# Stacking q and k through a DRAM scratch: one store and six loads in place of twelve transfers

## The diff under test

A stack step no longer moves each head by itself. It first stores the two chunks of `qkp` that belong to it, both parts (512 KB), in a scratch in DRAM, one slot per step of a batch. SP waits until that store has landed. Then it issues six loads, one for each of two groups and three roles; each takes one part of four heads (128 KB) to 32 partitions of `qs` or `ks`. `high` now waits for the store, not for the stack. Before the store there is a wait for the loads of the same slot in the batch before.

```diff
-            (s_lo, {"low": 1}), (s_stack[0], {"stack": (192, 0)}), (s_stack[1], {"stack": (0, 192)}),
+            (s_lo, {"low": 1}), (s_parts, {"stack": 16}), (s_stack[0], {"stack": (96, 0)}), (s_stack[1], {"stack": (0, 96)}),
...
                         after(sp, s_lo, "low", t, 2 * i + 1)
+                        after(sp, s_stack[i % 2], "stack", t - 1, i)
...
-                        for j in range(HG):
+                        sp.dma_start(qk_parts[i], qkp[:, :, src:src + 2, :]).then_inc(s_parts, 16)
+                        after(sp, s_parts, "stack", t, i)
+                        for o in range(2):
                             for r, role in enumerate(roles):
-                                sp.dma_start(m[r * D:(r + 1) * D, first:first + 2, j, :],
-                                             qkp[j * D:(j + 1) * D, 0 if role == "hi" else 1, src:src + 2, :]
-                                             ).then_inc(s_stack[i % 2], 16)
+                                heads = qk_parts[i, :, 0 if role == "hi" else 1, o].rearrange("(j d) s -> d j s", d=D)
+                                sp.dma_start(m[r * D:(r + 1) * D, first + o], heads).then_inc(s_stack[i % 2], 16)
...
-                            after(act, s_stack[half % 2], "stack", used, half)
+                            after(act, s_parts, "stack", used, half)
...
+    qk_parts = scratch("qk_parts", [C, P, 2, 2, S], F16)
```

More of the change, by code:

```diff
@@ L186, in attention_order, with attention_stage @@
     return [*OPENING, *(step for step in turns if step not in OPENING)]
-def attention_stage(nc, x, ctxT, attn_w, biases, rope, x1, xn2T, peak, ident):
+def attention_stage(nc, x, ctxT, attn_w, biases, rope, x1, xn2T, peak, ident, qk_parts):
     with ExitStack() as ctx:
@@ L252, in attention_stage @@
         s_sum, s_hi, s_lo = sem("rope_sum"), sem("hi"), sem("lo")
-        s_stack = [sem("k_stacked"), sem("q_stacked")]
+        s_parts, s_stack = sem("qk_parts_out"), [sem("k_stacked"), sem("q_stacked")]
         s_sfull, s_sread = sem("sc_full"), sem("sc_read")
@@ L1499, in block_program @@
         peak_x, ident = sb("peak_x", [P, ST], F32), sb("ident", [P, P], F32)
-        attention_stage(nc, x, ctxT, attn_w, [b_qkv[0], b_qkv[1], b_qkv[2], b_o], rope, x1, xn2T, peak_x, ident)
+        attention_stage(nc, x, ctxT, attn_w, [b_qkv[0], b_qkv[1], b_qkv[2], b_o], rope, x1, xn2T, peak_x, ident, qk_parts)
         ffn_stage(nc, wf, xn2T, x_int, g_raw, u_raw, w_down, x1, out, peak_x, ident)
```

## The program it belongs to

```python
q = proj(query, Wq, bq)          # [B, 16, 512, 32]
k = proj(key, Wk, bk)
q = q * cos + _rotate_half(q) * sin
k = k * cos + _rotate_half(k) * sin
scores = jnp.einsum('bhsd,bhtd->bhst', q, k) * scale
scores = jnp.where(causal[None, None], -jnp.inf, scores)
attn = jax.nn.softmax(scores, axis=-1)
out = jnp.einsum('bhst,bhtd->bhsd', attn, v)
```

## Where the time went without the edit

| what | value |
| --- | --- |
| median of 3 runs | 1697.01 us |
| the profiled execution: time, span | 1694.99 us, 1693.1 us |
| TensorE busy in the span | 1498.7 us (89%) |
| VectorE busy | 1264.9 us (75%) |
| ScalarE busy | 905.8 us (53%) |
| the stack's transfers: k, q | 192 and 192, 64 KB each, 2.0 us from issue to landing (median) |
| stores of x1 and loads of the residual | 256 KB each |

### One profiled run, no edit

How to read it: one execution, slowest core, us unless ns; L and a number is a source line. 1 busy time by engine, 2 the same in 40 slices (tenths; PEclk the granted TensorE clock), 3 DMA queues, 4 the chain that set the end, 5 groups by cost and what they waited for, 6 DMA issues and landing times.

```text
span 1693.1 us, 24224 instructions
## 1 busy us (share of the span) xinstructions
PE 1498.7 (89%) x9104; PEld 715.6 (42%) x9104; DVE 1264.9 (75%) x2335; ACT 905.8 (53%) x1192; POOL 215.2 (13%) x284
## 2 busy tenths in 40 slices
PE   4799999999999999974899999999999601999997
PEld 2244454554545454431444444444444200444443
DVE  4788999999999989863755556389998988454441
ACT  3355556565656555541333333399969987443340
POOL 3211232323333323122000000000000000000000
PEclk9799999999999999996899999999999855999999
DMA  5222223333333322223544553477752589253442
GB/s 192 81 64 71 78 87 99 103 88 113 88 100 92 100 69 74 84 89 144 211 153 160 212 190 135 174 280 291 287 199 118 190 320 364 81 211 137 161 162 93
DMA packets 96389, 251.69 MB, mean 149 GB/s; under 512 B 13328, under 2 KB 38160, under 8 KB 92816
## 3 DMA queue, kind: packets, MB, share of 16 engines
q1 hardware_dynamic: 96272, 250.14, 42.4%
HBM read 139.73 MB, written 84.93 MB: 133 GB/s over the span
## 4 chain that ended last, share of the span: by engine, by line
PE 40%; issue 7%; ACT 4%; DVE 1%; DMA 0%; SPq 0%; POOL 0%; POOLq 0%; ACTq 0%; DVEq 0%
PE f_bank L806 24%; PE f_bank L1455 14%; ACT f_gq L1089 2%; ACT f_stage L1069 1%; PE f_bank L1420 1%; ACT f_size L1096 1%; DMA f_res<-scratch_x 0%; ACT f_sig L1082 0%; DVE f_res L1396 0%; DVE f_gq L1321 0%; DVE f_xp L1215 0%; DVE f_oi L1379 0%; DVE f_xi L1209 0%; ACT f_xp L1056 0%; DVE f_peak_u L1251 0%
## 5 line engine op out<-in xcount | busy, mean ns | idle before, releaser
L1455 PE MATMUL f_bank<-f_w_up_down,f_op 128*128 128x512 f16 x1152 | 250.2, 380 | 95.0 <-DVE f_op L1389 95.0
L567 DVE CUSTOM_DVE_ANT_0 a_sc<-a_sc,a_causal 128x512 f32<-128x512 f32 (+3 forms) x512 | 239.6, 514 | 40.5 <-PE a_sc L676 38.8
L806 PE MATMUL f_bank<-f_xp,f_w_gate 128*128 128x512 f16 x1152 | 255.7, 383 | 6.9 <-DVE f_xp L1215 6.9
L806 PE MATMUL f_bank<-f_xp,f_w_up_down 128*128 128x512 f16 x1152 | 249.8, 379 | 4.6 <-ACT f_stage L1069 4.6
L485 ACT ACTIVATE a_pt<-a_sct 128x512 f32<-128x512 f32 x320 | 179.8, 592 | 111.9 <-PE a_sct L700 111.3
L1069 ACT ACTIVATE f_stage<-f_bank 128x512 f32<-128x512 f32 x192 | 108.1, 593 | 200.9 <-PE f_bank L806 187.5
L1455 PEld LDWEIGHTS f_bank<-f_w_up_down,f_op 128*128 128x128 f16 x1152 | 112.9, 98 | 232.3 <-issue 97.4
L806 PEld LDWEIGHTS f_bank<-f_xp,f_w_gate 128*128 128x128 f16 x1152 | 113.4, 99 | 142.5 <-issue 10.2
L806 PEld LDWEIGHTS f_bank<-f_xp,f_w_up_down 128*128 128x128 f16 x1152 | 112.3, 98 | 142.0 <-ACT f_stage L1069 5.9
L408 POOL TENSOR_TENSOR a_rot<-a_rot,a_sin 128x512 f32<-128x512 f32 x64 | 90.9, 1426 | 370.7 <-DVE a_rot L545 370.7
L676 PE MATMUL a_sc<-a_ks,a_qs 96*128 96x512 f16 (+3 forms) x512 | 122.4, 305 | 8.1 <-DVE a_mx L567 7.3
(11 more groups left out here) (151 smaller groups left out, 2259.0 us busy)
## 6 DMA issues: line engine op xcount, KB each, us to landing
f_u<-scratch_u_raw SPq DMA_DIRECT2D x62, 768.0 KB, 5.8
scratch_g_raw<-f_stage SPq DMA_DIRECT2D x32, 768.0 KB, 3.3
f_raw<-scratch_g_raw SPq DMA_DIRECT2D x32, 768.0 KB, 4.9
scratch_u_raw<-f_stage SPq DMA_DIRECT2D x32, 768.0 KB, 3.6
a_ks<-a_qkp SPq DMA_DIRECT2D x192, 64.0 KB, 2.0
a_qs<-a_qkp SPq DMA_DIRECT2D x192, 64.0 KB, 2.0
f_wraw<-in_wf SPq DMA_DIRECT2D x36, 256.0 KB, 4.5
a_xt<-in_x SPq DMA_DIRECT2D x8, 1024.0 KB, 6.2
```

Of the source, the lines that this page charges most:

```text
L567: last = dve.tensor_tensor_reduce(bank[:, col:col + w], bank[:, col:col + w], causal[:, S - w:], 1.0, LOWEST, ALU.add, ALU.max, accum_out= ...
L806: last = pe.matmul(bank, left(a, c), right(z, c), start=n == 0, stop=n == 3 * chunks - 1)
L1455: last = pe.matmul(bank[:, (i * ST + st) % 8].rearrange("p (r n) -> p r n", r=C), op[:, c, a, j, cols], w_down[:, rows_of, z, ic % C, :], ...
```

## A guess before measuring

TensorE was taken to bound the attention part, busy 87.92 us of an 88 us batch. Waits of a few tenths of a microsecond in six batches, about 1.5 us in all, gave 1698.5 us, range 1695.5 to 1704.

## Measured

Change in run time: +0.24%.

The changed kernel takes 1699.99 us (median of 20 runs, 1697.55 to 1705.55) against 1696.76 us for the kernel before (20 runs beside them). The ratio is 1.0024, 95% interval 1.0017 to 1.0031: about 4 us slower by the ratio, 3.2 us by the medians. The forecast was 1698.5 us in a range of 1695.5 to 1704.0. The profiled execution took 1699.41 us, with a span of 1697.5 us against 1693.1 us before.

What follows compares the result with a forecast made beforehand.

Steps and rivals of the forecast that it cites:

- TensorE is the limit, and a stack costs time only if it lands too late: Attention part: TensorE is busy 87.92 us of an 88 us batch; a stack costs only if landing after TensorE wants it.
- No path to a gain: Attention part: nothing on TensorE, VectorE or ScalarE gets shorter; chance of faster by over 0.2% is 0.07.
- The store must follow a full queue and lands 7.3 us after its issue: Second q stack: store issued at 344.85 us behind two 256 KB stores, its 512 KB landing near 352.1 us.
- The loads issue at 0.4 to 0.65 us each and land 2.6 us later: Second q stack: six loads after the store, the last landing at 356.8 to 358.1 us, against first scores at 357.13.
- A wait of 0 to 1 us in the six batches that have a load of x ahead of the stack, likeliest 1.5 us in all: TensorE at the second q stack: 0 to 6 us in all, likeliest a few tenths of a microsecond per batch.
- the case given the greatest chance, within 0.2%: Whole kernel: time within 0.2% of the kernel before, chance 0.63, against 0.30 for slower and 0.07 for faster.

## Review

### Why the prediction was right in its mechanism and short in its sum

**What was measured, and its cause.** The change made the kernel about 4 us slower (ratio 1.0024, interval 1.0017 to 1.0031; 1699.99 against 1696.76 us). A stack is the step that lays out q or k of eight heads for the product of the scores; a batch has four. The cause is one of them, the second q stack, in four of the eight batches: TensorE waits 0.71, 0.28, 1.58 and 0.74 us for its last load, 3.3 us in all, where the kernel before waits for no stack. Its store to DRAM landed there only 7.2 to 8.5 us after SP, the engine that issues all transfers, had sent it out. With only that stack sent by DRAM the kernel took 1701.34 against 1695.37 us; with every stack but that one, 1696.37 us, which is not told apart from before (ratio 1.0006, 0.9997 to 1.0015).

**"TensorE is the limit, and a stack costs time only if it lands too late": right.** From 300 to 388 us TensorE was busy for 87.92 us before the change, so each wait goes straight into the time. That only the landing matters is shown by the kernel in which all 32 stacks go by DRAM but the two stores of x1 (rows finished two batches earlier) stand behind the stack instead of ahead of it: the same bytes, no wait for a stack, 1696.13 against 1695.37 us (ratio 1.0007, 0.9998 to 1.0015).

**"No path to a gain": right.** The transfers went from 384 to 224, and SP's issue for a stack from 8.67 us to 0.93 + 2.72 us. In between SP waited for its store, and TensorE had not been waiting for SP before: from 75 to 690 us its only waits were for VectorE, 5.2 us. The other 24 stacks, whose stores landed in 3.0 to 5.8 us, gave no measurable gain when they alone were changed.

**"The store must follow a full queue and lands 7.3 us after its issue": right.** In the batch that the forecast worked out (from 344.85 to 352.1 us) it took 7.29 us (346.63 to 353.92). Across the four batches the store landed 7.2 to 8.5 us after its issue; where less was ahead of it, 3.0 to 5.1 us. One more store of 512 KB ahead of it raised the four waits from 3.3 to 8.1 us. The Trainium skill, page "DMA: Bandwidth & Descriptors", section "Queues, rings and completion order", says that each DMA engine takes the descriptors of one issuing queue in the order of its ring. The trace agrees: in the fourth batch the load of x, the store of xn2, the two stores of x1 and the stack's store, issued in this order, landed at about 350.5, 351.5, 352.1, 352.7 and 353.9 us.

**"The loads issue at 0.4 to 0.65 us each and land 2.6 us later": nearly right.** Six loads were issued in 2.72 us, 0.45 each. The last landed 3.0 us after its issue, 0.4 longer than the 2.6 taken from the old transfers between two places in SBUF. (The forecast's own sum is a little off: five issue times behind 352.1 us give 354.1 to 355.4, not 354.2 to 355.5.)

**"A wait of 0 to 1 us in the six batches that have a load of x ahead of the stack, likeliest 1.5 us in all": the mis-sized term.** Two errors offset each other in part. The batches were four, not six: the first two have the load of x ahead of the stack but no stores of finished rows from two batches earlier (xn2 and x1), and their stores landed in 3.8 and 4.1 us, in time. And the wait was not a few tenths in each but 0.83 us in the mean, up to 1.58 where the store took 8.5 us and its last 1.3 us ran at 16 to 33 GB/s, after about 400. The forecast worked out one batch, the fourth, where the wait was 0.28 us, and took the others to be like it. The sum is 3.3 us instead of 1.5. It stayed inside the stated 0 to 6 us, and the time inside the range; but the case given the greatest chance, within 0.2%, is not clearly the one that came: the interval of the measured change straddles 0.2%, with its middle above.

**What stays open.** Of the 4.4 us by which the profiled span grew, 3.6 arose in the four batches. Of the rest, 0.45 us was there before any stack was issued, and the remainder is not explained. Why the end of the store trickled in the fifth batch (8.5 us to landing, against 7.2 to 7.6 us in the other three) is not shown. A small cost of the traffic by itself is not excluded: with every stack but the late one by DRAM the interval reaches 1.0015. The kernel with only the late stack sent by DRAM was timed at 1.0025 to 1.0050, more than the 3.2 us of waits in its profiled execution account for; the other executions were not traced.

### What to carry to other kernels

Fewer transfers by way of a buffer in DRAM trade issue time for a round trip: the loads may not start before the store has landed, and here the store landed 3.0 us after its issue with little ahead of it on its queue, and 7.2 to 8.5 us after it behind four other transfers. Before such a change, look for each consumer at the room between the last landing and the first use (2.2 us here), and at what stands in the queue just ahead; the median time to landing (3.6 us for the store) hides the few places where it is 7 to 8.5 us. Where the room is short, try moving transfers that nobody waits for behind the one that counts: here that took the wait away (1696.13 against 1695.37 us).

### What the runs showed of the hardware that was not expected

A wait of TensorE can cost more than its length. In the kernel with one more store of 512 KB ahead of the second q stack, TensorE waited 1.99, 1.65, 2.54 and 1.89 us for that stack. These are the busy times of the stretches behind the four waits, then of the third wait itself and of two stretches inside the last two (length, PE, PEld, DVE, ACT, POOL, granted clock, DMA share, GB/s):

```profile
271.00:275.00 4.00, 3.67 (x23) 2.04 (x24) 3.16 (x8) 0.33 (x1) 2.86 (x5) 1.00 0.06 21
361.00:365.00 4.00, 3.68 (x23) 2.05 (x24) 3.49 (x9) 0.49 (x2) 3.05 (x5) 1.00 0.01 4
...
452.00:456.00 4.00, 3.81 (x11) 1.46 (x12) 2.49 (x6) 0.00 (x0) 2.10 (x5) 0.58 0.04 10
544.00:549.00 5.00, 5.00 (x19) 2.12 (x20) 2.80 (x7) 0.01 (x1) 2.60 (x5) 0.66 0.00 0
...
449.60:452.20 2.60, 0.06 (x2) 0.04 (x2) 2.57 (x5) 1.55 (x3) 1.33 (x2) 0.95 0.91 265
...
453.00:455.00 2.00, 2.00 (x6) 0.73 (x5) 1.97 (x5) 0.00 (x0) 1.26 (x3) 0.50 0.00 0
545.00:547.00 2.00, 2.00 (x6) 0.76 (x5) 1.83 (x5) 0.00 (x0) 1.69 (x4) 0.50 0.00 0
```

Behind the waits of 1.99 and 1.65 us the granted clock stayed at 1.00, the level of 2.4 GHz. Behind those of 2.54 and 1.89 us it was 0.58 and 0.66 in the mean and 0.50, the level of 1.2 GHz, for some 2 us inside; twelve matmuls took 4.14 and 4.39 us there instead of 2.75. The length of the wait alone does not order the four, since 1.99 us cost nothing more and 1.89 us did. In the changed kernel the clock stayed at 1.00 behind all four of its waits, up to 1.58 us. So the cost of a late stack is not proportional to its lateness. This rests on one traced execution of each kernel.
